# Inverse softmax sums turned as eight rows and spread by transfers, and routing weights carried behind the experts' rows

## The chip, the cores and the metric

The kernel runs on one core of a Trainium2 chip. The metric is the device time of one execution, in microseconds. The engines are PE (TensorE, the matrix unit), ACT (ScalarE), DVE (VectorE), POOL (GpSimd) and SP (SyncE); each runs its own list of instructions in order and waits for the others by semaphores. SP computes nothing here: it issues transfers (DMAs).

## The reference, cut to what matters

A transformer block with attention and a mixture of experts, for 8 batches of 256 tokens with 256 features. Attention has 32 heads in 8 groups of 4, width 64, with a sliding window and a sink logit for each head. The softmax is applied as unnormalised exponentials whose sum, sink included, is divided out later.

```
h = layernorm(x) * (1 + ca) + sa
q, k, v = h @ Wq + bq, h @ Wk + bk, h @ Wv + bv        # 32, 8, 8 heads of 64
scores = rope(q) @ rope(k).T, NEG outside the window
attn = softmax([scores, sink])[:, :-1] @ v
x = x + ga * (attn @ Wo + bo)
h = layernorm(x) * (1 + cb) + sb
ids, w = grouped top 6 of sigmoid(h @ gate_w) + bias, of 64 experts;  w = 2.5 * w / sum(w)
y[token] = sum over its 6 experts of w * expert(h[token])   # up to 48 tokens of a batch for an expert
x = x + gb * (y + shared_expert(h))
```

Here a batch is one sequence of 256 tokens. The experts' slots are filled over all 8 batches, 48 slots for each of the 64 experts; a token that finds no slot gets nothing from that expert.

## The kernel before, in words

**Steps.** The attention stage runs 64 steps, one for each batch and group of four heads, plus two to empty the pipeline. A step is called n; b and l are the batch and the place in it (0 to 7), counted two steps behind. In step n, PE makes the scores of n, turns the exponentials of n-1 (`turn_probs`, one transposition for each head, called P0 to P3), projects the queries of n+2 (`project`), multiplies the normalised heads of n-2 by the output weights (`project_out`), and multiplies the turned exponentials of n-1 by the values (`values`, called PV). In four of the eight steps of a batch it projects keys or values of the next batch too. The feed-forward part of the previous batch (second norm, router, choice of experts, positions in the experts' slots, shared expert) is spread over the steps: the norm ends in l=1, the router in l=2, the choice in l=4, the slots in l=5, and POOL scatters the token rows to `expert_rows_in` in l=6 and 7.

**Turn banks.** P0 to P3, SUMS and PV share two PSUM banks by turns, in the order in which `step_units` names them. `claim` makes PE wait until the bank's last user has been copied out. ACT copies out P0 to P3 (L604).

**Sums.** `inverse_sums` (DVE) makes 1 over the sum for 128 tokens x 8 (two halves of the sequence, four heads). `widen_inverse` (ACT, L642) repeats each number 64 times, `turn_inverse` (PE, L1368) turns the result in four transpositions, after `project_out`, and `sums_out` (ACT) copies it to `sums_t`, where each head's sum lies on 64 partitions. `heads_out` (DVE, L835) multiplies PV by `sums_t`, one step later, and releases the bank of PV; P1 of that step takes the same bank, so PE waits for `heads_out` before P1.

**Routing weights.** A row in `expert_rows_in` is 256 features and 16 numbers of which nine say which slots its token has. `route_weights` and `route_match` (DVE, in l=6, 1 and 2) put the six weights of each token into `slot_weight`.

**SP's list.** In the start it loads weights and constants and writes zeros over `expert_rows_in` (L504). In the steps it only fetches a gate once a batch and clears a piece of `expert_rows_out` in eight of the steps. After the last step's entry it loads the weights of 13 of 16 chunks of four experts: six chunks once a place is free, seven after the last output projection.

**Experts.** After the attention block, rows are loaded, turned, and run through the experts by chunks; the results go by indirect DMA to `expert_rows_out` (up to six rows of a token next to each other). `meta`, the 16 numbers of each slot, is loaded by SP; `targets` (DVE) needs it. At the end each batch is gathered (six rows of a token); PE sums four of the six through `diag` matrices that ACT fills with the token's weights, DVE adds the other two times their weights, the gate and `x`.

## Time and profile before

| | us |
|---|---|
| median of 3 runs | 903.36 |
| lowest and highest | 898.71, 904.38 |
| the profiled execution | 897.51 |
| its span, first to last instruction | 895.7 |
| PE busy | 828.4 (92%) |
| DVE busy | 670.5 (75%) |
| ACT busy | 591.1 (66%) |
| POOL busy | 398.2 (44%) |

The span is counted from the first instruction; all times of rows are us from there. Rough stages: up to 26 us loading and first projections, 26 to 738 us the 64 steps, 738 to 776 us the last batch's router and scatter, 776 to 841 us the experts, then the gathers and sums.

### The profile page before, as it was taken

What the parts mean: (1) busy time and instruction counts of PE and PEld (TensorE: products, weight loads), DVE (VectorE), ACT (ScalarE), POOL (GpSimd) and SP (SyncE); (2) the same over time, 40 slices, a digit from 0 to 9 for tenths busy, and PEclk for the clock granted to TensorE, in tenths of its full rate; (3) what the DMA queues carried; (4) which work ended last, traced back from release to release, by engine and by line L of the source; (5) the groups of instructions that cost most, each with busy time, mean ns of one, the idle gap of its engine ahead of it and who ended that gap; (6) DMA issues with size and microseconds to landing.
All of it is one profiled execution on the core that took longest, in us unless ns stands there. A gap on an engine that the chain in (4) does not pass through costs nothing. (4 is left out here: it accounts for less than half of the span.)

```text
span 895.7 us, 22501 instructions
## 1 busy us (share of the span) xinstructions
PE 828.4 (92%) x8495; PEld 688.8 (77%) x8495; DVE 670.5 (75%) x1871; ACT 591.1 (66%) x1798; POOL 398.2 (44%) x358
## 2 busy tenths in 40 slices
PE   8899999999999999999999999999999988599375
PEld 7787888888788878887888788878887768477163
DVE  4786566887888788878887888788878748377055
ACT  3588667866786678677967796779677741045342
POOL 3644332366336633663457346724672442146300
PEclk9799999999999999999999999999999999899699
DMA  8812030204020301120001000100020379592485
GB/s 308 278 42 72 1 95 2 72 21 127 15 67 30 78 21 53 46 59 2 2 4 27 1 2 4 27 2 2 3 27 2 128 210 326 132 269 72 170 305 205
DMA packets 51403, 74.11 MB, mean 83 GB/s; under 512 B 10675, under 2 KB 43811, under 8 KB 51168
## 3 DMA queue, kind: packets, MB, share of 16 engines
q1 hardware_dynamic: 38400, 61.69, 21.1%
q10 hardware_dynamic: 7088, 6.88, 3.8%
q0 software_dynamic: 5808, 4.09, 1.6%
q8 instruction: 69, 1.13, 0.5%
q14 instruction: 38, 0.31, 0.1%
HBM read 50.49 MB, written 34.66 MB: 95 GB/s over the span
## 5 line engine op out<-in xcount | busy, mean ns | idle before, releaser
L660 ACT ACTIVATE probs<-sc,neg_max 128x256 f32<-128x256 f32 x512 | 236.6, 492 | 6.1 <-DVE neg_max L812 5.5
L604 ACT ACTIVATE probs_t<-tb 128x512 f32<-128x512 f32 x256 | 139.6, 594 | 101.6 <-PE tb L1345 100.3
L518 POOL TENSOR_TENSOR rope_a<-rope_a,rope_b 128x512 f32<-128x512 f32 x80 | 103.1, 1289 | 224.0 <-DVE rope_b L799 224.0
L805 DVE TENSOR_REDUCE row_max<-sc 128x4 f32<-128x1024 f32 x128 | 156.0, 1219 | 35.3 <-PE sc L1333 35.3
L1345 PE MATMUL tb<-ident,probs 128*128 128x128 f32 x1024 | 139.2, 277 | 9.5 <-issue 5.5
L1345 PEld LDWEIGHTS tb<-ident,probs 128*128 128x128 f32 x1024 | 111.9, 141 | 22.5 <-issue 13.7
L1359 PE MATMUL tb<-probs_t,v 128*64 128x256 f32 x1024 | 124.6, 385 | 0.0
L1382 PE MATMUL op<-wo,heads_t 128*128 128x256 f32 x512 | 122.2, 382 | 0.8 <-DVE heads_t L835 0.8
L205 POOL TENSOR_TENSOR q_t<-rope_a,q_t 128x512 fp32r<-128x512 f32 x64 | 82.7, 1292 | 89.4 <-ACT q_t L637 89.3
L660 ACT ACTIVATION_READ_ACCUMULATOR probs<-sc,neg_max 128x1 f32 x512 | 115.5, 226 | 0.0
L1333 PE MATMUL sc<-k_t,q_t 32*128 32x256 f32 x3072 | 110.8, 289 | 0.0
L525 POOL DMA_INDIRECT expert_rows_in<-h,scatter_index x89 | 87.3, 981 | 47.9 <-DVEq L1061 24.8
L1333 PEld LDWEIGHTS sc<-k_t,q_t 32*128 32x128 f32 x3072 | 97.8, 188 | 13.9 <-issue 13.9
L1382 PEld LDWEIGHTS op<-wo,heads_t 128*128 128x128 f32 x512 | 93.1, 192 | 11.5 <-DVE heads_t L835 1.2
L1306 PE MATMUL pj<-ht_hi,w_hi 128*128 128x256 f32 x312 | 95.7, 307 | 3.9 <-DVE rope_b L799 1.9
L1359 PEld LDWEIGHTS tb<-probs_t,v 128*64 128x64 f32 x1024 | 67.8, 136 | 39.7 <-issue 12.0
L1306 PE MATMUL pj<-ht_lo,w_hi 128*128 128x256 f32 x312 | 88.3, 283 | 0.0
L1306 PE MATMUL pj<-ht_hi,w_lo 128*128 128x256 f32 x312 | 88.2, 283 | 0.0
L799 DVE SCALAR_TENSOR_TENSOR rope_a<-pj,bias,cos 128x256 f32<-128x256 f32 x156 | 74.7, 479 | 16.7 <-PE pj L1306 16.4
L799 DVE SCALAR_TENSOR_TENSOR rope_b<-pj,bias,sin 128x256 f32<-128x256 f32 x156 | 74.1, 475 | 0.0
L642 ACT ACTIVATE inv_wide<-inv_sum 128x512 f32<-128x512 f32 x64 | 41.7, 652 | 44.5 <-DVE inv_sum L827 44.5
L1306 PEld LDWEIGHTS pj<-ht_hi,w_hi 128*128 128x128 f32 x312 | 59.3, 190 | 8.0 <-issue 5.9
(207 smaller groups left out, 1436.5 us busy)
## 6 DMA issues: line engine op xcount, KB each, us to landing
expert_rows_out<-zero SPq DMA_DIRECT2D x8, 1536.0 KB, 6.5
w_gate_up<-in_w_gate_up SPq DMA_DIRECT2D x16, 768.0 KB, 9.8
gathered<-expert_rows_out SPq DMA_DIRECT2D x8, 1536.0 KB, 8.6
w_down<-in_w_down SPq DMA_DIRECT2D x16, 384.0 KB, 12.6
expert_rows_in<-zero SPq DMA_DIRECT2D x1, 3264.0 KB, 12.9
mod_b<-modulation ACTq DMA_DIRECT2D x8, 384.0 KB, 6.5
rows<-expert_rows_in SPq DMA_DIRECT2D x13, 192.0 KB, 9.0
w_raw<-in_wqkv SPq DMA_DIRECT2D x8, 256.0 KB, 8.4
```

The costliest lines, as they stand in the source:

```text
L205: return dve_or_pool.tensor_tensor(lo, full, hi.bitcast(F32), ALU.subtract)
L518: nc.gpsimd.tensor_tensor(rope_a[:, job.par], rope_a[:, job.par], rope_b[:, job.par], ALU.add).then_inc(roped, 1)
L525: nc.gpsimd.indirect_dma_start(xbuf, bass.IndirectOffsetOnAxis(ap=scatter_index[:, i, j:j + 1], axis=0), h2[:, b % 2, i], None, bounds_che ...
L604: nc.scalar.activation(dst, tb[bank][:, :], ACT.Copy).then_inc(drained[bank], 1)
L660: nc.scalar.activation(probs[:, par, i, h], sc[:, h, i], ACT.Exp, bias=neg_max[:, par, i, h:h + 1], accum_out=row_sum[:, par, i, h:h + 1]) ...
L799: nc.vector.scalar_tensor_tensor(out, unit_bank(job)[:, e * S:(e + 1) * S], k["bias"][:, job.u, e:e + 1], table, ALU.add, ALU.mult).then_i ...
L805: nc.vector.tensor_reduce(row_max[:, par, :, heads].rearrange("p i h -> p h i"), sc[:, heads], AX.X, ALU.max)\
L1306: last = nc.tensor.matmul(unit_bank(job)[:, e * S:(e + 1) * S], lhs, rhs, start=(j == 0), stop=(j == len(terms) - 1))
L1333: last = nc.tensor.matmul(sc[:, h, i], q_t[at, par, qp, e, i * P:(i + 1) * P], k_t[at, g, kp, e], start=False, stop=(e == 1 and qp == 1), ...
L1345: last = nc.tensor.transpose(tb[bank][:, j * S + i * P:j * S + (i + 1) * P], probs[:, par, i, h, j * P:(j + 1) * P], ident[:])
L1359: last = nc.tensor.matmul(out[c * D:(c + 1) * D, m], v[:, g, j, h * D:(h + 1) * D], probs_t[:, h, j], start=(j == 0 and m == 0), stop=(j = ...
L1382: last = nc.tensor.matmul(op[:, i], heads_t[:, m, i * P:(i + 1) * P], k["wo"][:, s * 2 + m], start=(s == 0 and i == 0 and m == 0), stop=(s ...
```

## The change

The order of the turn banks becomes P0, P1, SUMS, P2, P3, PV. The inverse sums are laid out as 8 columns (head within its half, half of the heads, half of the sequence), and PE turns these 8 columns in one transposition, `turn_sums`, after P1 and ahead of the projection. DVE copies the 8 rows of 128 to SBUF (`turned_sums`, after the first pair of row maxima) and SP spreads each row over 64 partitions of `sums_t` by a DMA of its own, eight DMAs a step (`spread_inverse`), at the head of SP's entry of the step; `heads_out` waits for all eight. `widen_inverse`, `turn_inverse`, `sums_out` and `inv_wide` go.

Rows in `expert_rows_in` have 352 numbers instead of 272: behind the features two tails of 48, one for even and one for odd experts, with the nine numbers of before in both and the 32 weights of the token for that parity. `route_weights` becomes five instructions in l=5, ahead of the slots (before: five in l=6), and writes them there; `route_match` goes. In the experts' stage `meta` has 48 numbers a slot, DVE zeroes it at the head of the stage instead of POOL at the kernel's start, and ACT applies the weight of a slot's row to the expert's result as it copies it out (two instructions a chunk instead of one, the first after `meta` has landed). At the end PE sums with the identity, ACT fills no `diag`, and DVE adds with plain additions over both halves at once.

```diff
-ROW = M + 16
+META = 16
+TAIL = META + E // 2
+ROW = M + 2 * TAIL
...
-        names += [f"P{h}" for h in range(R)] + ["SUMS", HEADS_UNIT]
+        names += ["P0", "P1", "SUMS", "P2", "P3", HEADS_UNIT]
...
-        sink_exp = sb("sink_exp", [P, 2, NT, R])
-        row_sum = sb("row_sum", [P, 2, NT, R])
-        inv_sum = sb("inv_sum", [P, 2, NT, R])
+        sink_exp = sb("sink_exp", [P, 2, 2, R // 2, NT])
+        row_sum = sb("row_sum", [P, 2, 2, R // 2, NT])
+        inv_sum = sb("inv_sum", [P, 2, R * NT])
+        inv_t = sb("inv_t", [R * NT, P])
...
+            def spread_inverse(n):
+
+                await_drained(sp, n + 1, "SUMS")
+                if n > 0:
+                    sp.wait_ge(heads_done, n)
+                for row in range(R * NT):
+                    c, at = row // R, row % R * P
+                    sp.dma_start(sums_t[c * D:(c + 1) * D, at:at + P].unsqueeze(1),
+                                 inv_t[row:row + 1].unsqueeze(1).to_broadcast((1, D, P))).then_inc(sums_in, 16)
+
             def step(n, b, l):
+                if exists(n - 1):
+                    spread_inverse(n - 1)
                 if 0 <= b < PIECES // 2 and l in (2, 6):
...
-                nc.gpsimd.memset(early["meta"][:], 0.0)
...
-            def widen_inverse(n, par):
-
-                act.wait_ge(inv_done, n + 1)
-                nc.scalar.activation(inv_wide[:], inv_sum[:, par].unsqueeze(3).to_broadcast((P, NT, R, D)),
-                                     ACT.Copy).then_inc(inv_wide_done, 1)
...
-            def sums_out(n):
-                if n > 0:
-                    act.wait_ge(heads_done, n)
-                copy_out(n + 1, "SUMS", sums_t[:])
...
-                                         accum_out=row_sum[:, par, i, h:h + 1]).then_inc(probs_done, 1)
+                                         accum_out=row_sum[:, par, h % 2, h // 2, i:i + 1]).then_inc(probs_done, 1)
...
-                nc.scalar.activation(sink_exp[:, par], sink_arg[:, par], ACT.Exp).then_inc(sink_exp_done, 1)
+                nc.scalar.activation(sink_exp[:, par].rearrange("p c m i -> p i m c"),
+                                     sink_arg[:, par].rearrange("p i (m c) -> p i m c", c=2), ACT.Exp).then_inc(sink_exp_done, 1)
...
-                if exists(n - 1):
-                    widen_inverse(n - 1, 1 - par)
...
-                if exists(n - 1):
-                    sums_out(n - 1)
...
-                nc.vector.reciprocal(inv_sum[:, par], row_sum[:, par]).then_inc(inv_done, 1)
+                nc.vector.reciprocal(inv_sum[:, par], row_sum[:, par].rearrange("p c m i -> p (c m i)")).then_inc(inv_done, 1)
+
+            def turned_sums(n):
+                bank = await_full(dve, n + 1, "SUMS")
+                nc.vector.tensor_copy(inv_t[:], tb[bank][0:R * NT, 0:P]).then_inc(drained[bank], 1)
 
             def heads_out(n):
 
                 product = await_full(dve, n + 1, HEADS_UNIT)
-                await_drained(dve, n + 1, "SUMS")
+                dve.wait_ge(sums_in, 16 * R * NT * (n + 1))
                 if n > 0:
                     dve.wait_ge(op_done, n)
                 nc.vector.tensor_tensor(heads_t[:].rearrange("p m s -> p (m s)"), tb[product][:], sums_t[:], ALU.mult)\
...
+            def tails(fb):
+
+                return h2[:, fb % 2, :, M:].rearrange("p i (q z) -> p i q z", q=2)
...
                     pick(nc.vector.tensor_copy(scatter_index[:], kmiss[:]),
-                         nc.vector.tensor_copy(h2[:, fb % 2, :, M:M + 8], ktop[:]),
-                         nc.vector.tensor_copy(h2[:, fb % 2, :, M + 8], k["token"][:, fb * NT:(fb + 1) * NT]))
+                         nc.vector.tensor_copy(tails(fb)[:, :, :, 0:8], ktop[:].unsqueeze(2).to_broadcast((P, NT, 2, 8))),
+                         nc.vector.tensor_copy(tails(fb)[:, :, :, 8],
+                                               k["token"][:, fb * NT:(fb + 1) * NT].unsqueeze(2).to_broadcast((P, NT, 2))))
                     pick.ready()
                     dve.sem_inc(index_done, 1)
 
-            def route_weights(fb, part):
+            def route_weights(fb):
+
+                if fb > 1:
+                    dve.wait_ge(scattered, 16 * NT * K * (fb - 1))
+                pick(nc.vector.tensor_tensor(weight[:], sg[:, :, 0:E], sel[:], ALU.mult))
                 pick.ready()
-                if part == 0:
-                    pick(nc.vector.tensor_tensor(weight[:], sg[:, :, 0:E], sel[:], ALU.mult))
-                elif part == 1:
-                    pick(nc.vector.tensor_reduce(wsum[:], weight[:], AX.X, ALU.add))
-                elif part == 2:
-                    pick(nc.vector.reciprocal(wsum[:], wsum[:]))
-                elif part == 3:
-                    pick(nc.vector.scalar_tensor_tensor(weight[:], weight[:], ROUTE_SCALE,
-                                                        wsum[:].unsqueeze(2).to_broadcast((P, NT, E)), ALU.mult, ALU.mult))
-                else:
-                    pick(nc.vector.tensor_tensor(weight[:], weight[:], valid[:], ALU.mult))
+                pick(nc.vector.tensor_reduce(wsum[:], weight[:], AX.X, ALU.add))
+                pick.ready()
+                pick(nc.vector.reciprocal(wsum[:], wsum[:]))
+                pick.ready()
+                pick(*[nc.vector.scalar_tensor_tensor(tails(fb)[:, :, q, META:],
+                                                      weight[:].rearrange("p i (e q) -> p q i e", q=2)[:, q], ROUTE_SCALE,
+                                                      wsum[:].unsqueeze(2).to_broadcast((P, NT, E // 2)),
+                                                      ALU.mult, ALU.mult) for q in range(2)])
...
-            def route_match(fb, i):
-
-                pick.ready()
-                pick(*[nc.vector.scalar_tensor_tensor(match[:, j], key[:, i], ktop[:, i, j:j + 1], weight[:, i],
-                                                      ALU.is_equal, ALU.mult,
-                                                      accum_out=k["slot_weight"][:, fb * NT + i, j:j + 1]) for j in range(K)])
...
-                if l == 2 and fb > 0:
-                    route_match(fb - 1, 1)
...
                 if l == 5:
+                    route_weights(fb)
                     route_slots(fb, 0)
                     shared_out(fb)
                     for part in range(1, 3):
                         route_slots(fb, part)
                     for part in range(3):
                         route_index(fb, part)
-                if l == 6:
-                    for part in range(5):
-                        route_weights(fb, part)
-                if l == 1 and fb > 0:
-                    route_match(fb - 1, 0)
...
                     if exists(n):
                         row_maxima(n, par, pair)
                         negate_maxima(n, s, par, pair)
+                    if pair == 0 and exists(n - 1):
+                        turned_sums(n - 1)
...
-                for i in two:
-                    route_match(fb - 1, i)
...
                 route_chosen(fb)
+                route_weights(fb)
...
-                for part in range(5):
-                    route_weights(fb, part)
-                for i in two:
-                    route_match(fb, i)
...
-            def turn_inverse(n):
-                pe.wait_ge(inv_wide_done, n + 1)
+            def turn_sums(n, par):
+
+                pe.wait_ge(inv_done, n + 1)
+                if tickets.after_values[n + 1, "SUMS"]:
+                    pe.wait_ge(heads_done, n)
                 bank = claim(n + 1, "SUMS")
-                for m in range(2):
-                    for i in range(NT):
-                        last = nc.tensor.transpose(tb[bank][:, m * S + i * P:m * S + (i + 1) * P],
-                                                   inv_wide[:, i, 2 * m:2 * m + 2].rearrange("p h d -> p (h d)"), ident[:])
-                last.then_inc(filled[bank], 1)
+                nc.tensor.transpose(tb[bank][0:R * NT, 0:P], inv_sum[:, par], ident[:]).then_inc(filled[bank], 1)
...
                 if exists(n - 1):
                     for h in range(2):
                         turn_probs(n - 1, 1 - par, h)
+                    turn_sums(n - 1, 1 - par)
                 if now:
                     project((n + 2) // HKV, now)
...
                 if exists(n - 2):
                     project_out(n - 2, (n - 2) % HKV, b)
-                if exists(n - 1):
-                    turn_inverse(n - 1)
...
+            sp.wait_ge(meta_zeroed, 1)
             for q in range(2):
                 sp.dma_start(meta[q * PAIR_ROWS:q * PAIR_ROWS + CAP],
-                             xbuf.rearrange("(e two s) m -> two s e m", two=2, s=CAP)[q, :, :, M:]).then_inc(early["meta_in"], 16)
+                             xbuf.rearrange("(e two s) m -> two s e m", two=2, s=CAP)[q, :, :, M + q * TAIL:M + (q + 1) * TAIL]).then_inc(early["meta_in"], 16)
...
-                pe.wait_ge(diag_done, s + 1)
...
-                        last = nc.tensor.matmul(bank[:, n * M:(n + 1) * M], diag[:, s % 2, n, j], gathered[:, s % GATHERS, n, j],
+                        last = nc.tensor.matmul(bank[:, n * M:(n + 1) * M], ident[:], gathered[:, s % GATHERS, n, j],
                                                 start=(j == 0), stop=(j == RANKS_PE - 1))
...
-                nc.scalar.activation(out_rows[:, a % OUTS].rearrange("s p m -> s (p m)"), pd[a % 2][:], ACT.Copy)\
-                    .then_inc(out_done, 1)
+                if a == 0:
+                    act.wait_ge(early["meta_in"], 32)
+                for pair in range(CHUNK // 2):
+                    at = a * (CHUNK // 2) + pair
+                    nc.scalar.activation(out_rows[:, a % OUTS, pair], pd[a % 2][:, pair * M:(pair + 1) * M], ACT.Copy,
+                                         scale=meta[:, at, META + at:META + at + 1]).then_inc(out_done, 1)
...
-            for s in range(B + 1):
-                if s < B:
-                    if s > 1:
-                        act.wait_ge(summed, s - 1)
-                    for n in range(NT):
-                        for j in range(RANKS_PE):
-                            last = nc.scalar.activation(diag[:, s % 2, n, j], ident[:], ACT.Copy,
-                                                        scale=slot_weight[:, ORDER[s] * NT + n, j:j + 1])
-                    last.then_inc(diag_done, 1)
-                if s > 0:
-                    b = ORDER[s - 1]
-                    act.wait_ge(result_done, s)
-                    act.dma_start(result_at[:, b * NT:(b + 1) * NT], result[:, (s - 1) % 2]).then_inc(written[(s - 1) % 2], 16)
+            for s, b in enumerate(ORDER):
+                act.wait_ge(result_done, s + 1)
+                act.dma_start(result_at[:, b * NT:(b + 1) * NT], result[:, s % 2]).then_inc(written[s % 2], 16)
...
+            nc.vector.memset(meta[:], 0.0).then_inc(meta_zeroed, 1)
             nc.vector.memset(rows_t[:, :, :, CS:], 0.0).then_inc(padded, 1)
...
                 for j in range(RANKS_PE, K):
-                    for n in range(NT):
-                        so_far = pg[par][:, n * M:(n + 1) * M] if j == RANKS_PE else total[:, par, n]
-                        nc.vector.scalar_tensor_tensor(total[:, par, n], gathered[:, g, n, j],
-                                                       slot_weight[:, b * NT + n, j:j + 1], so_far,
-                                                       ALU.mult, ALU.add).then_inc(combine_step, 1)
-                    steps += NT
+                    so_far = pg[par][:].rearrange("p (n m) -> p n m", n=NT) if j == RANKS_PE else total[:, par]
+                    nc.vector.tensor_tensor(total[:, par], so_far, gathered[:, g, :, j], ALU.add).then_inc(combine_step, 1)
+                    steps += 1
...
             for a in range(NCHUNK):
-                pool.wait_ge(out_done, a + 1)
                 for pair in range(CHUNK // 2):
                     at = a * (CHUNK // 2) + pair
+                    pool.wait_ge(out_done, at + 1)
                     nc.gpsimd.indirect_dma_start(
```

## Rows read from the trace of the kernel before

**Rows 1.** Stretch: busy us of PE, PEld, DVE, ACT, POOL; clock, DMA share, GB/s

```profile
400.00:500.00 100.00, 98.30 (x1064) 82.52 (x1062) 85.46 (x235) 75.84 (x234) 52.83 (x47) 1.00 0.05 8
```

**Rows 2.** Timeline of PE in step n=3: start us, us, what, count

```profile
59.53 1.09 PE L1345 MATMUL tb<-ident,probs 128*128 128x128 f32 x8
60.38 0.37 PE L1306 MATMUL pj<-ht_hi,w_hi 128*128 128x256 f32 x1
...
64.50 0.60 PE L1368 MATMUL tb<-ident,inv_wide 128*128 128x128 f32 x4
65.03 1.95 PE L1359 MATMUL tb<-probs_t,v 128*64 128x256 f32 x16
```

**Rows 3.** Timeline of ACT in the same step

```profile
60.22 1.09 ACT L604 ACTIVATE probs_t<-tb 128x512 f32<-128x512 f32 x2 [1.29 <-PE tb L1345]
```

**Rows 4.** Groups by line, 100 to 700 us: busy us, mean ns | idle

```profile
L642 ACT ACTIVATE inv_wide<-inv_sum 128x512 f32<-128x512 f32 x54 | 35.3, 653 | 40.0 <-DVE inv_sum L827 40.0
L799 DVE SCALAR_TENSOR_TENSOR rope_a<-pj,bias,cos 128x256 f32<-128x256 f32 x135 | 64.7, 479 | 14.0 <-PE pj L1306 13.7 <-issue 0.3
```

**Rows 5.** Timeline of PE: first instruction of steps n=2, 10, 34 and 42

```profile
47.80 0.61 PE L1325 MATMUL sc<-mask_b,ident_b 128*128 128x256 bf16 x4
...
131.84 0.61 PE L1325 MATMUL sc<-mask_b,ident_b 128*128 128x256 bf16 x4
...
397.20 0.61 PE L1325 MATMUL sc<-mask_b,ident_b 128*128 128x256 bf16 x4
...
485.87 0.39 PE L1325 MATMUL sc<-mask_b,ident_b 128*128 128x256 bf16 x2
```

**Rows 6.** Timeline of PE and ACT in a step with l=1

```profile
410.28 1.09 ACT L673 ACTIVATE h<-x,nmr,y 128x256 f32<-128x256 f32 x2 [1.26 <-DVE nmr L966]
411.28 1.06 ACT L604 ACTIVATE probs_t<-tb 128x512 f32<-128x512 f32 x2
...
412.00 1.11 PE L1345 MATMUL tb<-ident,probs 128*128 128x128 f32 x8 [0.55 <-ACT probs_t L604]
```

**Rows 7.** Timeline of DVE, steps n=2 and n=3

```profile
48.99 0.65 DVE L835 TENSOR_TENSOR heads_t<-tb,sums_t 128x512 f32<-128x512 f32 x1
...
57.47 0.69 DVE L835 TENSOR_TENSOR heads_t<-tb,sums_t 128x512 f32<-128x512 f32 x1
59.65 1.23 DVE L805 TENSOR_REDUCE row_max<-sc 128x4 f32<-128x1024 f32 x1 [1.48 <-PE sc L1333]
```

**Rows 8.** Timeline of SP's queue: zeroing, and two loads of weights

```profile
36.28 0.61 SPq L504 DMA_DIRECT2D expert_rows_in<-zero  x1
...
706.86 0.33 SPq L1569 DMA_DIRECT2D w_gate_up<-in_w_gate_up  x1
...
709.95 0.44 SPq L1569 DMA_DIRECT2D w_gate_up<-in_w_gate_up  x1
```

**Rows 9.** DMA issues: count, KB each, median us to landing

```profile
expert_rows_in<-zero SPq DMA_DIRECT2D x1, 3264.0 KB, 12.9
...
modulation<-mod_t SPq DMA_DIRECT2D x1, 48.0 KB, 1.5
```

**Rows 10.** DMA, 733.4 to 737.9 us in 40 slices, and one transfer

```profile
GB/s 37 0 36 1 3 3 0 0 0 9 100 91 91 100 82 100 82 91 91 55 91 100 82 91 82 100 82 82 100 55 0 0 18 91 91 82 100 73 109 93
mod_b<-modulation ACTq DMA_DIRECT2D x1, 384.0 KB, 6.3
```

**Rows 11.** As rows 1: loading beside compute, and gathers

```profile
712.00:718.00 6.00, 5.07 (x80) 3.67 (x79) 1.86 (x6) 3.60 (x15) 0.00 (x0) 1.00 1.01 342
...
844.00:850.00 6.00, 2.30 (x6) 1.83 (x6) 0.00 (x0) 0.00 (x0) 0.00 (x0) 0.50 1.01 418
```

**Rows 12.** As rows 1: PE after a stop in step n=64

```profile
729.00:730.00 1.00, 0.94 (x6) 0.96 (x6) 0.00 (x0) 0.60 (x1) 0.69 (x2) 0.50 0.95 236
```

**Rows 13.** Timeline of DVE in the experts' stage

```profile
785.58 0.35 DVE L1821 TENSOR_TENSOR hit<-meta,own_slot 128x192 f32<-128x192 f32 x1
...
856.85 0.87 DVE L1850 SCALAR_TENSOR_TENSOR total<-gathered,slot_weight,pg 128x256 f32<-128x256 f32 x2 [0.18 <-PE pg L1732]
```

More of the change, by code:

```diff
@@ L163, in build @@
         ident = sb("ident", [P, P])
[L164 removed]
         early = dict(
             rows=sb("rows", [HALF, ROWS, 2, M]), rows_in=[ctx.enter_context(nc.semaphore(f"rows_in{i}")) for i in range(ROWS)],
[L167 removed]
+            meta_in=ctx.enter_context(nc.semaphore("meta_in")))
         with ExitStack() as c:
@@ L199, in build @@
             attention(nc, t, k, w, early, late, xbuf, ybuf, mod_dram)
-        experts(nc, t, w, early, x, ident, slot_weight, xbuf, ybuf, mod_dram)
+        experts(nc, t, w, early, x, ident, xbuf, ybuf, mod_dram)
 def split(dve_or_pool, hi, lo, full):
@@ L1575, in load_rows, with experts @@
         .then_inc(early["rows_in"][a % ROWS], 16)
-def experts(nc, t, w, early, x, ident, slot_weight, xbuf, ybuf, mod_dram):
-    held, rows, meta = w["held"], early["rows"], early["meta"]
+def experts(nc, t, w, early, x, ident, xbuf, ybuf, mod_dram):
+    held, rows = w["held"], early["rows"]
     with ExitStack() as c:
@@ L1598, in experts @@
         out_rows = sb("out_rows", [P, OUTS, CHUNK // 2, M])
+        meta = sb("meta", [P, E // 2, TAIL])
         own_slot = sb("own_slot", [P, E // 2])
```

17 lines of the change are left out of this document (6 added, 11 removed).

## The prediction

> **What bounds the kernel now.** I read the windows first. In the attention steps PE is busy 98.30 of 100 us at a granted clock of 1.00, while DVE, ACT and POOL stand at 85, 76 and 53 [rows 1]: the steps cost what PE has to issue. DVE comes next, with 14.5% to spare. The starts of the steps in PE's timeline give the rate: 47.80 to 131.84 is 84.0 us for the eight steps n=2 to 9, and 397.20 to 485.87 is 88.67 us for eight steps of a middle batch, 11.1 a step [rows 5]. Then the timelines of one step show what the change touches: the four transpositions of the widened sums on PE, ACT's copies, and DVE's `heads_out` and row maxima [rows 2, 3, 7]. Last come SP's queue and the table of DMA issues, since the change puts eight transfers into every step [rows 8 to 10].
>
> **PE and ACT, part by part.** `turn_inverse` starts at 64.50 and PV at 65.03 [rows 2]: 0.53 us, of which I count 0.43 as four transpositions and the rest as the first one's start. One transposition stays, 0.11, so PE is spared 0.32 a step, and 0.53 at most. ACT is spared the widening of 0.65 [rows 4] and a copy of 0.55, half of the 1.09 of the pair in [rows 3]. ACT isn't late in a plain step, and I count that at nothing; if it were, the same 1.2 us would come off.
>
> The new place has a price. `turn_sums` takes the bank of P0, so PE has to wait until ACT has copied P0 out. ACT starts that copy at 60.22 and one of the two takes about 0.6 [rows 3]: it ends near 60.82. P1 is issued at 60.38, where the projection starts now [rows 2]. PE stands for about 0.45, and the projection, P2, P3, `project_out` and PV are queued behind it. The start of PE's pipe comes on top. I take 0.2 net a step, between -0.32 (no stall) and +0.7. In l=1 the second norm stands ahead of P0's copy on ACT (410.28, then the copy at 411.28) [rows 6], about 1.0 later than in a plain step; PE stood 0.55 there already, behind the projection. I take 1.4 net, between 0.5 and 2.3. In l=6 of before the routing weights lay behind the step's work; in l=5 they now lie ahead of the slots, about 1.3 us of DVE (an estimate: five instructions of 2 to 128 columns, all under the 0.48 of 256 columns [rows 4], so 2.4 at most), and `heads_out` behind them: I take 0.7 a batch, between 0 and 1.4. Over seven batches and 50 plain steps that is 10 + 9.8 + 4.9, about +24 us if nothing else limits the steps. `route_match` (twelve products a batch on DVE) is spared beside PE's work and counted at nothing.
>
> **The spread.** Each step now moves eight times 64 x 512 B, 262,144 B, and each DMA reads one partition. Neither such a transfer nor its rate is in the trace of before, so I bound it. SP's loads of weights follow each other at 0.5 us (six issues from 706.86 to 709.95) [rows 8], so the eighth goes out 3.6 us after the first. A transfer out of SBUF took 1.5 us from issue to landing for 48 KB [rows 9], nearly all of it fixed.
>
> The low bound: `mod_b` reads the same 3 KB over and over for 128 partitions, at 82 to 100 GB/s [rows 10]. By 91 GB/s the eight move in 2.9 us, the issues bound them, and the last lands 3.6 + 1.5 = 5.1 us after the first issue. The high bound: if all the reads of a row go through one place that gives what one of the 16 engines gives, I take the fastest stretch, 418 GB/s at a DMA share of 1.01 [rows 11], by 16: 26.1 GB/s, 262,144 B in 10.0 us, and with 1.5 fixed 11.5. I choose the high one, because `mod_b`, the only row that rereads a source, already falls to a quarter of [rows 11] with 3 KB of source, and here the source is 512 B on one partition.
>
> The Trainium skill ("SBUF — State Buffer", section "Door 1: The DMA port swizzle") says that "DMA bandwidth depends on how many of the 16 SBUF ports your partitions reach" and puts partitions 0 to 3 on one port and 4 to 7 on another; it gives 27.6 GB/s for a transfer on partitions 0 to 3. No run here shows it. By its figure, as an estimate, the eight would take 9.5 instead of 10.0 us, and the forecast below would be some 33 us lower.
>
> What the landing releases: `heads_out` waits for all eight on DVE, and behind it on DVE stand the row maxima of the next step, the rope products and all that PE's scores and turns wait for. The next spread in turn waits for that `heads_out` (it reads `sums_t`) and for `turned_sums`, which stands behind the first row maxima. So there is a loop of one step: spread X, `heads_out` 0.69, row maximum 1.23 [rows 7], its negation and `turned_sums`. For these two, of 4 and 128 columns and so well under the 0.65 of 512 [rows 7], I put 0.33 together (0.2 to 0.7). Without X that is 2.25; with X = 11.5 a step takes 13.75 where nothing else stands in the loop.
>
> **The sum for X = 11.5.** To 8 x 13.75 = 110.0 come what DVE does in the loop in some steps: eight key products by 0.48 [rows 4], 3.8, and the norm's statistics, its Newton steps and the end of routing, which I estimate at 3.5 (0 to 6). A middle batch then takes 117.3 against 88.67 [rows 5]: +28.6, six times +172. The first eight steps have the 3.8 alone: 113.8 against 84.0, +30. The last batch has no keys to project: I count 28.6 - 3.8, +25. The loop is hidden while 8 x (2.25 + X) + 7.3 is under 88.67, that is X under 7.9. What PE loses in this case (0.45 for P0's copy) lies beside the loop and costs nothing.
>
> At the start, the zeroing of `expert_rows_in` is issued at 36.28 and took 12.9 us for 3,264 KB [rows 8, 9]. With 352 numbers in place of 272 it takes 16.7 and ends near 53.0. The first spread is behind it in the same queue: it lands near 63.5, where `heads_out` ran at 48.99 [rows 7]: +14.5. If the spread were quick, 4 of that would stay.
>
> At the end SP's last spread, in step n=64 near 729 [rows 12], comes ahead of the experts' weights, whose first six chunks were issued at 706.86. All 13 chunks of 1,152 KB, 15.3 MB, then start near 733 on the clock of before; at 342 to 418 GB/s [rows 11] they end at 770 to 778, and rows 3 to 7 and `meta` are queued behind them. DVE uses `meta` at 785.58 [rows 13]. I take +5, between 0 and 12. Here POOL's scatter goes to `targets` and ACT's first copy of results as well, since that copy now waits for `meta`. In the combination four scaled additions by 0.435 [rows 13] become two of 512 columns at about 0.69 [rows 7]: 0.4 less for each gather, of which three lie on the last chain, -1.2. The two copies a chunk for one on ACT, 16 times, lie beside the experts' work on PE.
>
> Together 14.5 + 30 + 172 + 25 + 5 - 1.2 = +245. The profiled execution took 897.51 (span 895.7); 897.5 + 245 = 1142.8. The median of the runs shown is 903.36, higher by 0.65%, and in its terms the sum is 1150.
>
> **Rivals.** (A) The spread is hidden, X under 7.9, as `mod_b`'s rate has it. Then 24 + 4 + 5 - 1.2 = +32, about 935 by the median, 918 to 952. For it speaks that all queues together stood at a share of 0.05 in the steps [rows 1]. (B) Two sources are read beside each other, and X is about 8.5: a step takes 10.75, a batch 86 + 7.3 = 93.3, +4.6; six times 28, and 6 + 8 + 3 + 3.8 for first batch, start, last batch and end: +49, with some of A's stalls about 965 (940 to 1030). (C) The other side: P0's copy is out before PE needs the bank, because ACT has lost 1.2 us of work a step. It decides at a stall under 0.32 and needs A's quick spread: 0.32 x 64 = 20 less, with 4 + 5 - 1.2 on the other side about 890. Against it speaks that ACT waited 1.29 for PE before that copy and started as soon as P0 was turned [rows 3]: ACT's spare time doesn't make it earlier. (D) The gain and the stall cancel, within 1% (which is about what a measurement of this kernel can tell from no change). (E) In the long steps PE stands 3.7 us of a mean 14.7 (117.3 by 8), and its clock falls: the granted clock was 0.50 when PE took up work after a stop in n=64 [rows 12], where 1.00 is 2.4 GHz and 0.50 is 1.2 GHz. PE's work, 98.3% of 11.1, 10.9 us a step, could then pass the loop. A stretch with PE busy 5.07 of 6 had 1.00, and one with 2.30 of 6 had 0.50 [rows 11]; here it would be 74%, between them. It would add up to 5 us a step, 300 in all.
>
> **How the numbers follow.** The spread that bounds the steps, as summed, 0.55: its own range is 1070 (X = 10.3, the landing hidden in the issues, and no loss at the end) to 1190 (X = 12). A 0.17, B 0.14, C 0.05, D 0.05, E 0.04. The forecast is that of the likeliest, 1150. The range leaves out C, most of D, the low end of A and E: 920 to 1190. Faster by over 1% is C, 0.05; within 1% D and the low end of A, 0.06; slower 0.89.
>
> **What would show it.** Right, if DVE's longest wait in each step stands ahead of `heads_out` and is ended by the transfers into `sums_t`; if those land some 8 us or more after the last issue; if PE's step starts lie 14.7 apart on the mean of a middle batch; and if PE's busy share there falls to about 74%. The wait at P0 shows as PE idle ahead of `turn_sums` and the projection, ended by `probs_t`, 0.45 in a plain step. SP's first load of weights should come after the last spread, and `hit` at about the old distance plus 5 from the end of the steps. The forecast is wrong if `heads_out` waits for PV rather than for transfers, or if spreads of two rows run beside each other, and too low if PE's clock in the steps is under 1.00.

## The result and the profile after

The changed kernel takes 1133.66 us (median of 4 runs, 1129.95 to 1142.57) against 901.62 of the kernel before (898.71 to 904.38): a ratio of 1.2589 with a 95% interval from 1.2499 to 1.2678. The forecast was 1150, from 920 to 1190. The profiled execution took 1131.67, its span is 1129.9: 234.2 us longer than before (895.7).

I cut both spans at DVE's `heads_out`, the 64 instructions that write `heads_t`, and took the differences:

| stretch | before | after | more | predicted |
|---|---|---|---|---|
| up to the first `heads_out` | 48.99 | 58.38 | 9.4 | 14.5 |
| the next eight steps | 84.03 | 109.49 | 25.5 | 30 |
| six middle batches, together | 531.32 | 685.93 | 154.6 | 172 |
| the last seven steps | 70.90 | 95.16 | 24.3 | 25 |
| from the last `heads_out` to the end | 160.46 | 180.94 | 20.5 | 5 - 1.2 |

A middle batch takes 114.3 us instead of 88.55, and PE no longer fills it. The windows of the same batch as in [rows 5], from one `heads_out` to the eighth after it, say so for the changed kernel (columns as in [rows 1]):

```profile
512.74:626.85 114.11, 94.36 (x927) 76.09 (x923) 70.93 (x193) 59.84 (x192) 46.52 (x41) 0.93 0.43 26
```

and for the kernel before:

```profile
398.38:487.05 88.67, 86.97 (x947) 72.88 (x947) 74.54 (x210) 67.00 (x207) 45.57 (x41) 1.00 0.06 9
```

PE's share falls from 98% to 83%. It would be 76% with the old work at the old clock (86.97 of 114.11); the granted clock of 0.93 on the mean would account for most of the rest (86.97 by 0.93 is 93.5), since PE's instructions are longer where it is lower.

What ends the wait is in the page's list of costliest groups:

```profile
L836 DVE TENSOR_TENSOR heads_t<-tb,sums_t 128x512 f32<-128x512 f32 x64 | 44.2, 690 | 240.2 <-DMA sums_t<-inv_t 240.2
```

DVE stands 240.2 us in all ahead of `heads_out`, in 58 of 64 steps, and each time it is the spread that ends it. The other six are one step in each of the second to seventh batches, the one with the routing weights and slots: there DVE's own work lasts longer than the transfers. DVE's timeline of one step, and SP's queue in it:

```profile
485.33 0.16 DVE L809 SCALAR_TENSOR_TENSOR neg_max<-row_max,neg_sink 128x4 f32<-128x4 f32 x1
485.41 0.27 DVE L828 COPY inv_t<-tb 8x128 f32<-8x128 f32 x1
...
498.58 0.69 DVE L836 TENSOR_TENSOR heads_t<-tb,sums_t 128x512 f32<-128x512 f32 x1 [6.96 <-DMA sums_t<-inv_t]
```
```profile
485.71 6.61 SPq L457 DMA_DIRECT2D sums_t<-inv_t  x8
492.36 0.59 SPq L447 DMA_DIRECT2D expert_rows_out<-zero  x1
```

The last of the eight is issued by 492.3 and `heads_out` starts at 498.58: six us are left in which `heads_out` no longer waits for an issue. (This step is a long one: the eight issues take 6.06 us in the median of the 64 steps, and `heads_out` starts 4.55 us after the last of them.) Over all 64 steps the time from the end of the copy to `heads_out`, the X of the prediction, has a median of 10.7 us (10.2 to 14.6). On PE the same wait looks like this, in the step's second block of turned exponentials, which needs the bank that `heads_out` reads:

```profile
494.84 0.66 PE L1336 MATMUL tb<-ident,probs 128*128 128x128 f32 x4
499.38 1.09 PE L1336 MATMUL tb<-ident,probs 128*128 128x128 f32 x4 [3.88 <-issue]
500.26 0.42 PE L1360 MATMUL tb<-ident,inv_sum 128*8 128x128 f32 x1
```

The trace calls the 3.88 us "issue", having found no releaser; that it ends with `heads_out` (498.58 + 0.69) names it. After the stop the same projection's matmuls take 0.41 us instead of 0.28: the granted clock was 0.50 from 499.4 to 502 us and 1.00 ahead of the stop.

The DMA strips inside one spread show how busy the 16 DMA engines were, in tenths, and the rate (40 slices from 486.2 to 492.2 us):

```profile
DMA  0000245874585584776685775686776778377999
GB/s 19 0 0 0 31 31 31 34 28 30 25 31 27 21 31 17 27 27 30 24 27 21 27 24 21 24 31 24 27 24 24 27 27 27 14 51 113 171 232 191
```

The rate lies flat around 26 GB/s until the clearing of `expert_rows_out` and `mod_b` come beside it at the right end. Between 40 and 90% of the engines' time is taken meanwhile, so it is not one engine that moves all of it. The rate is that of the high bound in the prediction. The Trainium skill ("SBUF — State Buffer", "Door 1: The DMA port swizzle") gives 27.6 GB/s for partitions 0 to 3; the strip agrees within its scatter.

At the end, the first load of weights is at 944.81 (before: 706.86, [rows 8]) and `hit` at 1022.20, 73.2 us behind the last `heads_out` (before: 785.58 [rows 13], 50.3 behind):

```profile
988.63 1.34 ACTq L1563 DMA_DIRECT2D rows<-expert_rows_in  x3
...
996.25 7.21 SPq L1563 DMA_DIRECT2D rows<-expert_rows_in  x5
1003.51 12.84 SPq L1621 DMA_DIRECT2D meta<-expert_rows_in  x2
...
1022.20 0.36 DVE L1805 TENSOR_TENSOR hit<-meta,own_slot 128x192 f32<-128x192 f32 x1 [11.99 <-DMA rank<-in_rank]
```

The three loads of rows that ACT issues take 15.4 us to land where they took 3.0, and the two of `meta` take SP 12.84 us to issue alone. Before the change the same part of SP's list ran so:

```profile
775.66 2.59 SPq L1574 DMA_DIRECT2D rows<-expert_rows_in  x5
778.29 2.02 SPq L1631 DMA_DIRECT2D meta<-expert_rows_in  x2
```

From SP's first issue of rows to `hit` it is 25.9 us instead of 9.9, which is 16 of the 23 us; the other 7 lie ahead of it. The size of `meta` is not the reason, as the runs below show: with the larger `meta` but the weights loaded early, its two issues took 1.70 us (no transfers in the steps) and 2.27 us (routing half alone), and 12.20 us where the weights were held back. From `hit` to the end it is 107.7 us against 110.1: 2.4 are given back, which I put down to the simpler combination.

### The profile page after: what moved, and what is told of

The parts are those of the page before. It is cut to its first block and busy times, and to the rows that moved or that the text cites. A ratio compares the mean times of both kernels' runs of the same rounds, so it can differ in the third digit from the quotient of the medians.

```text
span 1129.9 us, 22310 instructions
## 1 busy us (share of the span) xinstructions
PE 892.1 (79%) x8303; PEld 723.9 (64%) x8303; DVE 635.4 (56%) x1728; ACT 516.4 (46%) x1622; POOL 398.3 (35%) x357
## 5 line engine op out<-in xcount | busy, mean ns | idle before, releaser
L615 ACT ACTIVATE probs_t<-tb 128x512 f32<-128x512 f32 x256 | 145.0, 596 | 342.8 <-PE tb L1336 342.1
L1336 PE MATMUL tb<-ident,probs 128*128 128x128 f32 x1024 | 168.2, 307 | 129.6 <-issue 127.7
L1336 PEld LDWEIGHTS tb<-ident,probs 128*128 128x128 f32 x1024 | 130.6, 158 | 149.9 <-issue 142.0
L836 DVE TENSOR_TENSOR heads_t<-tb,sums_t 128x512 f32<-128x512 f32 x64 | 44.2, 690 | 240.2 <-DMA sums_t<-inv_t 240.2
L1372 PE MATMUL op<-wo,heads_t 128*128 128x256 f32 x512 | 127.7, 394 | 4.9 <-DVE heads_t L836 4.9
L1297 PE MATMUL pj<-ht_hi,w_hi 128*128 128x256 f32 x312 | 110.1, 353 | 9.9 <-DVE rope_b L796 8.1
L1297 PE MATMUL pj<-ht_hi,w_lo 128*128 128x256 f32 x312 | 102.4, 328 | 0.0
L1297 PE MATMUL pj<-ht_lo,w_hi 128*128 128x256 f32 x312 | 102.3, 328 | 0.0
L1297 PEld LDWEIGHTS pj<-ht_hi,w_hi 128*128 128x128 f32 x312 | 73.2, 235 | 20.1 <-issue 14.8
L1297 PEld LDWEIGHTS pj<-ht_hi,w_lo 128*128 128x128 f32 x312 | 74.2, 238 | 0.0
## 6 DMA issues: line engine op xcount, KB each, us to landing
expert_rows_in<-zero SPq DMA_DIRECT2D x1, 4224.0 KB, 14.7
```

What stands on the lines that cost most here:

```text
L615: nc.scalar.activation(dst, tb[bank][:, :], ACT.Copy).then_inc(drained[bank], 1)
L1297: last = nc.tensor.matmul(unit_bank(job)[:, e * S:(e + 1) * S], lhs, rhs, start=(j == 0), stop=(j == len(terms) - 1))
L1336: last = nc.tensor.transpose(tb[bank][:, j * S + i * P:j * S + (i + 1) * P], probs[:, par, i, h, j * P:(j + 1) * P], ident[:])
L1372: last = nc.tensor.matmul(op[:, i], heads_t[:, m, i * P:(i + 1) * P], k["wo"][:, s * 2 + m], start=(s == 0 and i == 0 and m == 0), stop=(s ...
```

## The experiments

The span of a program that leaves part of the change out is cut in the same way; "a batch" is the mean of the six middle ones.

### Is it the place that is read?

Three runs change only how the 262,144 bytes of a step are read, a fourth halves them. In the first, ACT issues four of the eight transfers, behind its first two exponentials:

```diff
-for row in range(R * NT):            # SP
+for row in range(R):                 # SP: rows 0 to 3
+for row in range(R, R * NT):         # ACT, after exps(n, par, 0): rows 4 to 7
```

> The four rows for the upper half of sums_t (partitions 4 to 7 of inv_t) are issued by ACT, behind the first two exponentials, the other four by SP, so that both groups are under way together. Theory (a place in SBUF that gives about 26 GB/s to all readers; rows 0 to 3 and rows 4 to 7 lie at two such places): 131 KB from each in 5.0 us beside each other, the wait from turned_sums to heads_out falls from 10.7 to 6.5 to 8 us, at or under the 7.9 that are hidden, and the time falls to 935 to 990 us. Rival (a cost for each of the 512 packets, or the writing side): the wait stays near 10.7 and the time near 1130 us. Rival (SP's eight issues of 0.65 to 0.8 us bound it): the wait falls by about half as well, so this run is read beside the next.

The second is the same, with the rows turned to other partitions:

```diff
-inv_sum = sb("inv_sum", [P, 2, R * NT])
+inv_sum = sb("inv_sum", [P, 2, 64])      # columns 0 to 3 and 32 to 35
-inv_t[row:row + 1]
+inv_t[32 * c + row % R:32 * c + row % R + 1]
```

> As the run with two queues, but the rows issued by ACT are turned to partitions 32 to 35 instead of 4 to 7, which the Trainium skill (SBUF - State Buffer, Door 1: The DMA port swizzle) puts on the same port as 0 to 3. Theory of the source's place with the page's map: all 262 KB come from one place again, 10 us and 1.5 more, so the wait stays at 10.5 to 11.5 us and the time at 1120 to 1150 us. Rival (issues or queues bound it, or places that are single partitions): as the run with two queues, 935 to 990 us.

Measured: 1017.62 us and 1216.26 us (one run each, as for the two that follow; the kernel before took 896.1 beside all four). Both are above what was expected of them, the first by 28 us and the second by 66. Two queues that read partitions 0 to 3 and 4 to 7 save 116 us on the changed kernel; two queues that read 0 to 3 and 32 to 35 lose 83. The strips of the DMA, 509.8 to 517.4 us of the first and 504 to 512 of the second:

```profile
GB/s 0 0 0 0 0 0 27 38 32 40 67 59 43 49 27 46 35 70 62 57 51 35 51 40 43 84 68 46 65 51 49 89 81 19 0 0 0 0 0 0
```
```profile
GB/s 0 20 28 36 26 26 23 23 23 23 26 26 28 28 23 31 28 23 31 26 21 23 18 28 33 21 28 26 28 23 31 28 20 21 21 31 26 26 26 28
```

About 50 GB/s, twice 26, in the first; 26 in the second. The two runs write the same partitions from the same two queues. So neither the writing side nor the queue nor the single partition sets the rate, but a place that partitions 0 to 3 share with 32 to 35 and not with 4 to 7, which is how the Trainium skill ("SBUF — State Buffer", "Door 1: The DMA port swizzle") maps partitions to ports. X is 11.9 in the second where the changed kernel has 10.7. That the changed kernel, whose rows lie at both places, reads a little of its second beside its first would give that order; no run shows it.

In the first run the spread mostly stops being what DVE waits for, and something else takes its place, so the time misses its range although X is within its own. The waits of DVE between 300 and 650 us (engine, line, waited for, us in all, times, longest):

```profile
DVE row_sum L833 <- ACT sink_exp L665: 45.2, 19, 5.4
```

ACT spends its time issuing (0.5 to 0.85 us for one transfer, 2.19 us of idle "issue" ahead of the next copy of turned exponentials), so its exponentials and the sums behind them are late. A batch takes 100.2 us with X at 7.6.

The third keeps SP and its eight transfers, but turns the rows to partitions 0, 4, 8, ... 28:

```diff
-inv_sum = sb("inv_sum", [P, 2, R * NT])
+inv_sum = sb("inv_sum", [P, 2, 32])      # the eight columns lie four apart
-inv_t[row:row + 1]
+inv_t[4 * row:4 * row + 1]
```

> One queue and eight transfers as in the changed kernel, but the eight rows are turned to partitions 0, 4, 8, ... 28 (the columns of the sums lie four apart). Theory of the source's place: a transfer still reads one place, so the wait falls only as far as the engines work at two transfers at once: if each engine goes straight to its part of the next transfer, the wait falls to the issues' bound, 5.3 to 6.6 us of issue and 1.5, 7 to 8 us, and the time to 940 to 990 us; if the transfers go one behind the other, the wait stays at 10 to 11 and the time at 1110 to 1140 us. Rival (cost of packets): 1130 us.

The fourth takes only half of each row:

```diff
-sums_t[c * D:(c + 1) * D, at:at + P] <- inv_t[row:row + 1]
+sums_t[c * D:(c + 1) * D, at:at + P // 2] <- inv_t[row:row + 1, 0:P // 2]
```

> Each of the eight transfers spreads only the first 64 of 128 numbers of its row (256 B packets, as many as before); the other columns of sums_t keep a constant, so half of the normalisation is left out. Theory (bytes from one place bound it): 131 KB in 5.0 us and 1.5 fixed, but not under the issues of SP, 5.3 to 6.6 and 1.5: a wait of 6.5 to 8 us and 935 to 990 us. Rival (a cost for each packet): the wait stays near 10.7 and the time near 1130 us.

Measured: 994.42 and 991.53 us, a batch 97.9 and 97.3, X 7.75 and 7.5. The third's strip, 514.3 to 525 us, and SP's issues in one of its steps; then the fourth's strip, 516.2 to 524.2 us:

```profile
GB/s 0 55 0 0 21 31 31 54 57 46 57 48 56 58 56 52 42 61 44 52 56 50 128 92 92 77 96 84 92 84 86 101 100 109 83 103 114 114 108 0
```
```profile
554.22 4.95 SPq L457 DMA_DIRECT2D sums_t<-inv_t  x8
```
```profile
GB/s 0 36 23 0 0 8 27 22 26 27 27 26 22 24 26 21 22 31 22 60 24 22 26 23 23 28 26 24 38 88 114 113 100 91 81 31 73 87 92 92
```

In the fourth there are as many packets of half the size, and the rate is again 26 GB/s: it is bytes that count, and a cost for each packet is out. The third reads at about 50 GB/s (until `mod_b` comes beside it), not at eight times 26. SP issued its eight transfers in 4.95 us (the median of the 64 steps), 0.62 each, and 32,768 B in 0.62 us are 53 GB/s: the issues bound it, as expected if engines run ahead into the next transfer.

The two runs also give the fixed part of X. From the end of the last issue to `heads_out` it is 2.3 us at the shortest in the third and 1.7 in the fourth. The last transfer has 32 KB in the one and 16 KB in the other, so 16 KB take 0.6 us there, which is some 26 GB/s once more, and about 1.0 us is left beside the moving (an estimate from these two).

Both times lie just past the upper end of what was expected (990), though X fits. By my condition (X under 7.9 is hidden) a batch should have been about 92. DVE still waits for the spread, in the third run between 300 and 650 us:

```profile
DVE heads_t L836 <- DMA sums_t<-inv_t: 30.9, 17, 5.0
```

against 83.6 us in 21 waits of the changed kernel in the same stretch. Before the change the eight steps of a batch are not alike: from one `heads_out` to the next it is 7.88 us in the shortest and 16.28 in the longest (means of five batches). A loop of 2.25 + 7.6 = 9.9 is hidden in the long ones and not in the short. In the third run the step that was shortest takes 12.23 (`mod_b` is in the queue in it, and its X is 10.5), the one that was longest 15.72. My condition compared the sums over a batch, as if a short step could borrow from a long one.

### What does the new place cost without the transfers?

> The eight transfers are left out altogether, and heads_out doesn't wait for them: it multiplies by a constant, so the normalisation by the sums is left out; turn_sums, the copy of its rows and all of the new routing weights stay. What is left in the steps is the price of the new place of turn_sums and of the moved routing work. The prediction's term (0.2 in a plain step, 1.4 in l=1, 0.7 for l=5): a middle batch of 88.55 + 3.4 = 92, the whole near 925 to 940 us. Rival (with the wait gone PE is spared 0.32 a step and the stall is covered): a middle batch of 86 and 890 to 900 us. Rival (the transfers' wait alone made the runs with quick spreads long, 97 to 100 a batch): a middle batch near 88.5. At the end the weights go out early again: from the last heads_out to DVE's first use of meta, 50 to 56 us in place of 73.

```diff
-spread_inverse(n - 1)                                   # SP
-dve.wait_ge(sums_in, 16 * R * NT * (n + 1))             # heads_out
+nc.vector.memset(sums_t[:], 0.0)                        # once, at the start
```

Measured: 924.48 us against 900.11, a ratio of 1.0264 (1.0221 to 1.0307). A batch takes 92.07: +3.5, where the terms of the prediction give 0.2 x 6 + 1.4 + 0.7 = 3.3. By the routing half alone (below) 1.06 of it are the moved weights, put at 0.7, and so about 2.5 the new place, put at 2.6. PE's timeline shows the wait for P0's copy in the middle of a batch, a plain step and the one with l=1:

```profile
415.31 0.27 PE L1349 MATMUL tb<-ident,inv_sum 128*8 128x128 f32 x1 [0.34 <-ACT probs_t L604]
426.76 0.27 PE L1349 MATMUL tb<-ident,inv_sum 128*8 128x128 f32 x1 [1.97 <-ACT probs_t L604]
```

PE waits so in 57 of the 64 steps: 0.34 and 1.97, against the 0.45 and about 1.5 that I read out of [rows 2, 3, 6]. The end is 159.6 us, so without the spreads it is no longer than before, although the larger rows and `meta` are there.

The next run tries to buy the stall back:

```diff
-                    turn_sums(n - 1, 1 - par)
                 if now:
                     project((n + 2) // HKV, now)
+                if exists(n - 1):
+                    turn_sums(n - 1, 1 - par)
```

> As the run without transfers, but PE issues turn_sums behind the projection instead of ahead of it, so that ACT has time to copy P0 out of the bank. Theory (the wait for P0's copy is what the new place costs): the step is shorter than in the run before by 0.45 to 0.65 in a plain step and by 2 in l=1, a middle batch by 4 to 7 us, the time by 30 to 45 us, to 885 to 900. Rival (the stall is covered, or the cost is DVE's): within 5 us of the run before.

Measured: 937.58 us, 1.0409 (1.0385 to 1.0433), a batch 94.4, 2.3 longer than the run before. Both theories missed. DVE's waits, 300 to 650 us, in the run before and in this one:

```profile
DVE inv_t L817 <- PE tb L1349: 4.5, 12, 0.7
```
```profile
DVE inv_t L817 <- PE tb L1349: 24.4, 26, 1.1
```

`turned_sums` stands between the two pairs of row maxima on DVE. With PE later, DVE waits about 1 us in each step there, and the second pair and the rope products stand behind that wait. PE's own wait at `turn_sums` is gone in all but 8 steps, so the wait moved to DVE; that the delay of what PE needs from DVE makes the step longer is argued, not shown. The copy would have to move on DVE's list with it, which no run tries.

### What do the routing weights cost?

The hunks of the change that have to do with rows, `meta` and weights, alone, on the old sums:

> The old way of the sums (widening, four transpositions, ACT's copy) with the new routing weights behind the rows. Theory: the long end of the changed kernel (181 us from the last heads_out, against 160) is the work of the spreads, which kept the weights back, so here the end costs 0 to +5 less 1 to 3 for the combination, the zeroing 0 to +4 at the start, the moved weights 0.7 a batch: 895 to 910 us. Rival (the larger rows and the descriptors of meta, 288 KB in place of 96, make the end long): +12 to +20, 910 to 925 us.

Measured: 905.74 us against 900.11, 1.0075 (1.0049 to 1.0101). A batch takes 89.61, +1.06, and it lies in one step: 17.29 instead of 16.28 from one `heads_out` to the next, means of five batches, for the step with the weights ahead of the slots; the other seven differ by 0.13 at most. The end is 161.0 (before 160.5): `hit` comes 3.5 us later, and 2.9 are given back behind it.

Then the same with two edits, the weights one step earlier and `meta` ahead of the rows:

```diff
                     route_chosen(fb)
+                    route_weights(fb)            # end of l=4
                 if l == 5:
-                    route_weights(fb)
...
+            # SP: own_slot, rank, meta
             for a in range(ROWS_FIRST, ROWS):
                 load_rows(sp, early, xbuf, a)
-            # SP: meta, own_slot, rank
```

> As the run with the routing half alone, with two edits: route_weights at the end of l=4 instead of the head of l=5, and in the experts' stage the two small constants and meta are loaded ahead of the rows of chunks 3 to 7. Theory: the 1.07 us a batch by which the steps of that run were longer came from the weights ahead of heads_out in l=5, and go: -6; meta is there when DVE comes to it: -1 to -3; then 895 to 899, 0 to 1% under the kernel of before. Rival (DVE is as late in l=4): within 2 us of 905.7.

Measured: 900.39 us against 899.02, 1.002 (0.9995 to 1.0045), just above the range. A batch is 88.63, so the 1.06 is gone as expected. The end is not shorter (160.8), `hit` comes 55.6 us behind the last `heads_out`, later than without the second edit, and the version is level with the kernel before, not faster. The loads of weights ran at 264 to 269 GB/s there (745 to 765 us), at 302 to 308 in the run with the routing half alone (752 to 772); no run separates that from the edit.

### Why is the end 20 us longer?

At 252 GB/s the loads were slower than the 342 to 418 that I had used [rows 11]. The change had moved the weights' place in SBUF:

```diff
+            sa("pad", [P, 16])
             base = nc.sbuf_base
```

> The changed kernel with 64 bytes of unused SBUF ahead of the experts' weights. By the change these begin at byte 57,536 of a partition instead of 59,648, and the loads ran at 252 GB/s from 949 to 1005 us where they ran at 333 before; with the 64 bytes they begin at 57,600, again a multiple of 128. Theory (the place in the partition makes the loads slower): 333 GB/s, the end of the loads 10 to 14 us earlier and the whole 8 to 14 us shorter, 1118 to 1125 us. Rival (the loads are slow for another reason, as the transfers of meta and rows behind them): within 4 us of 1132.

Measured: 1136.15 us, loads at 252 to 257 GB/s from 956 to 1006 us. The theory fell. The next holds back chunks so that at most six are under way:

```diff
 for a in range(w["first"], w["held"]):
+    sp.wait_ge(w["weights_in"][a - w["first"]], 32)
     load_weights(sp, t, w, a)
```

> The changed kernel, with SP holding back the seventh to thirteenth chunk of the experts' weights until the chunk six before has landed, so that at most six chunks are under way, as before the change. Theory (thirteen chunks queued at once are moved more slowly, at 252 GB/s, because the queue is full; SP's issues take 2 to 2.8 us there): about 330 GB/s again, the loads end some 10 us earlier, and the whole is 8 to 14 us shorter, 1118 to 1126. Rival (the loads meet the scatter and the row loads, or the rate isn't the queue's): within 4 us of 1133, or longer where the waits leave gaps.

Measured: 1132.04 us, 256 to 265 GB/s. This one fell too. The last asks whether it has to do with the spreads at all:

```diff
 # old sums, new routing
+await_drained(sp, NG_ALL, "SUMS")        # the last step's sums are out
 for a in range(w["first"]):
     load_weights(sp, t, w, a)
```

> The routing half alone with the old sums, so without a single spread, but SP holds back the first six chunks of the experts' weights until the last step's sums have been copied out, which is where the changed kernel starts them (944.81, about 4 us ahead of the last heads_out). Theory (the long end of the changed kernel is the late start of the loads and what is queued behind them): from the last heads_out to the end 176 to 182 us in place of 161, loads at about 255 GB/s, 918 to 928 us as a whole. Rival (the larger rows, or an after-effect of the spreads in the queues): the end stays at 161 to 166 and the time at 905 to 911 us.

Measured: 932.82 us against 900.95, 1.0371 (1.0307 to 1.0434): 27 us more than the routing half alone, without a single spread. The time and the end are above even what the theory put. The end is 192.5 us instead of 161.0 in the profiled execution, the longest of five (937.36), and the loads run about as slowly as in the changed kernel; one of its windows:

```profile
755.00:765.00 10.00, 9.47 (x85) 9.18 (x84) 7.62 (x48) 1.21 (x3) 0.00 (x0) 1.00 1.03 233
```

So the late start of the loads is enough for a long end, by the same way: SP's issues of rows and `meta` take 14.84 and 12.20 us there. Here they start about 1 us ahead of the last `heads_out`, in the changed kernel 4.15 ahead, and the end is longer still than there, 192.5 against 180.9, which stays open. The rate itself, 233 to 265 GB/s when all 13 chunks go out there, stays unexplained: not the place in SBUF that I moved, not the number under way.

## Why the prediction was right

The sum was 1150 and the time 1133.66; the mechanism, spread bounds the step, is the one that was given 0.55.

- **The rate of the spread** was right: 26.1 GB/s reckoned, about 26 in the strip, and the runs with two places, one place and half the bytes show that it is what a place gives. The reason for choosing the high bound was weaker than the choice: `mod_b` rereads a source in DRAM, not in SBUF, and that one place gives a sixteenth of what all give was a supposition. X was taken as 11.5 and is 10.7: the fixed 1.5 us was too much by about 0.5 (1.0 by the third and fourth runs), and the rest isn't accounted for.
- **The loop** was right in its parts: `heads_out` 0.69, row maximum 1.22, negation 0.16 and copy 0.27 are 2.3 (taken 2.25).
- **A middle batch** was put at 117.3 and takes 114.3. With X = 10.7 the same sum gives 110.9, so the terms beside the loop were too small by 3.4. I had X the same in all steps. It is 12.6 on the mean in the step where `mod_b` is in the queue, in half of the batches with the clearing (12.90 in the one shown), and 11.6 in the step ahead of it, where DVE's routing work and not the spread is the last to end. Over the eight steps X adds up to 88.2 instead of 85.6, which is 2.6 of the 3.4.
- **The start** was put at +14.5 and is 9.4. The zeroing took 14.7 us, not 16.7, and landed at 51.8; the first `heads_out` came 6.5 us behind it, where 10.5 were put. At 26 GB/s the spread takes longer than that, so part of it moved before the zeroing had landed.
- **The end** is the term that was mis-sized: +5 put, 23 measured up to `hit` (73.24 against 50.34), 20.5 with what the combination gives back. The loads did start late, but they ran at 252 GB/s and not at 342 to 418, so that 15.3 MB are 61 us instead of 37 to 45, and SP's issues of rows and `meta` behind them took 20 us instead of 4.6, which had no term. It is above the upper bound of 12. The loads' late start was shown to be enough by itself.
- **PE's price** for the new place was said to cost nothing beside the loop; no run shows that by itself. Measured without the transfers it is 3.5 a batch with the routing against 3.3 put.
- **Rival A** needed X under 7.9, **B** put 965 at X = 8.5. Measured with X = 7.5 to 7.75 it is 991 to 994: the condition was one for the mean step, and the short steps don't hide it. **C** fell: without the transfers PE waits for P0's copy in 57 of 64 steps, 0.34 us in a plain one, against 0.32 spared. **E** happened in small: the granted clock is 0.93 on the mean of a batch, PE stays under the loop.
- **Three signs came out otherwise.** The transfers release `heads_out` about 4.5 us after the last issue, not 8 or more: the eight issues take 6.06 us, where I had the eighth go out 3.6 us after the first, and X is shorter. PE's share in a middle batch is 83%, not 74%. And the clock is under 1.00 without the forecast being too low, since PE's longer work lies beside the loop.

The errors went both ways and partly cancelled: -28 in the start and the steps, +17 at the end.

## What to carry to other kernels

Ahead of a transfer that reads one partition over and over, ask what a single place in SBUF gives, not what the queues give together: here 26 GB/s of more than 400, so 256 KB are 10 us, whether one queue reads them or two, and with packets of 512 as of 256 B. A wait of a fixed length in a pipeline of unequal steps is compared with the shortest step, not with the mean. When work is put at the head of a queue's list, count what was behind it at the end of the program as well: the loads that it kept back stand for about a tenth of the whole loss (20 of 234 us).

## What was not expected of the hardware

Reads of partitions 0 to 3 and 32 to 35 by two queues together move at 26 GB/s, those of 0 to 3 and 4 to 7 at about 50. Eight such issues take SP about 4.95 us (medians of 64 steps) where the places are apart, and also where the rows are half as long and at the two places of the changed kernel, but 6.06 in the changed kernel: a backlog at a slow source is seen in the issuing queue too. So it is with `meta`, whose two issues take 2.02 us before and 12.84 behind the loads. Loads of 15.3 MB that all start behind the last step run at 233 to 265 GB/s, where the first six chunks alone ran at 342 beside the last steps of the kernel before [rows 11]. But seven chunks at once ran at 333 there, at 302 to 308 and at 264 to 269 in the two runs with the routing half alone, so the late start isn't the only thing that sets the rate; that stays open.
